# Scaling the softmax operands at eviction and negating the maxima in the reduction, in a decoder layer on one core

### Which function is being tuned?

```python
scores  = einsum('bqd,bkd->bqk', Q, K) / sqrt(256)     # Q = ln(x) Wq + bq, K = ln(x) Wk + bk
x       = x + einsum('bqk,bkd->bqd', softmax(scores), V)
sim     = einsum('bhid,bhjd->bhij', q, k) * 64 ** -0.5  # q = ln(x) WqX, k from the context
x       = x + concat_heads(softmax(sim) @ v) @ Wout + bout
probs   = softmax(ln(x) @ Wr + br);  gate = max(probs);  idx = argmax(probs)
x       = x + gate * expert[idx](ln(x))                 # at most 256 tokens for each expert
```

### Which lines change?

The factor of the self-attention softmax (PSC, 1/16) is multiplied into A when its high and low parts are evicted, and into the dot products that give the bias terms; the factor of the cross-attention softmax (P2SC, 1/8) goes into KW in the same way. The low parts of these 18 evictions become scalar_tensor_tensor (scale, then subtract) in place of tensor_tensor. The exponentials then use scale 1. Every maximum is taken with `negate=True`, so the result is already the bias. For each tile this takes out five DVE operations: three at L1169, one at L1203, one at L1240; the one at L1242 changes its form.

```diff
+            def scale_of(q):
+                return {"am": PSC, "kw": P2SC}.get(q[0], 1.0)
...
-                        a(hi, src, ACT.Copy).then_inc(Q["unit_hi"], 1)
+                        a(hi, src, ACT.Copy, scale=scale_of(q)).then_inc(Q["unit_hi"], 1)
...
-                    v.tensor_tensor(lo, src, hi.bitcast(F32), ALU.subtract).then_inc(Q["unit_lo"], 1)
+                    if scale_of(q) == 1.0:
+                        v.tensor_tensor(lo, src, hi.bitcast(F32), ALU.subtract).then_inc(Q["unit_lo"], 1)
+                    else:
+                        v.scalar_tensor_tensor(out=lo, in0=src, scalar=scale_of(q), in1=hi.bitcast(F32), op0=ALU.mult,
+                                               op1=ALU.subtract).then_inc(Q["unit_lo"], 1)
...
-                    v.tensor_tensor_reduce(prod[:, n, :], w, bias[:], 1.0, 0.0, ALU.mult, ALU.add, to).then_inc(Q["dots_done"], 1)
+                    v.tensor_tensor_reduce(prod[:, n, :], w, bias[:], PSC, 0.0, ALU.mult, ALU.add, to).then_inc(Q["dots_done"], 1)
...
-                            last = a(p2_of(t)[0][:, n * M:(n + 1) * M], bank(5 + g)[:, o:o + M], ACT.Exp, bias=nb2[:, n:n + 1], scale=P2SC,
+                            last = a(p2_of(t)[0][:, n * M:(n + 1) * M], bank(5 + g)[:, o:o + M], ACT.Exp, bias=nb2[:, n:n + 1], scale=1.0,
...
-                    a(Pr[:], BIG[:, o:o + S], ACT.Exp, bias=nb, scale=PSC, accum_out=ssum).then_inc(Q["p_done"], 1)
+                    a(Pr[:], BIG[:, o:o + S], ACT.Exp, bias=nb, scale=1.0, accum_out=ssum).then_inc(Q["p_done"], 1)
...
-                        v.tensor_reduce(mx2[:, h0:h1], bank(5 + g)[:, 0:(h1 - h0) * M].rearrange("p (h m) -> p h m", m=M), AX,
-                                        ALU.max).then_inc(Q["max2"], 1)
-                        dve.wait_ge(Q["max2"], 3 * t + g + 1)
-                        v.tensor_scalar(nb2[:, h0:h1], mx2[:, h0:h1], -P2SC, None, ALU.mult).then_inc(Q["nb2_done"], 1)
+                        v.tensor_reduce(nb2[:, h0:h1], bank(5 + g)[:, 0:(h1 - h0) * M].rearrange("p (h m) -> p h m", m=M), AX,
+                                        ALU.max, negate=True).then_inc(Q["nb2_done"], 1)
...
-                        v.tensor_reduce(mx3, lg, AX, ALU.max).then_inc(Q["mx3_done"], 1)
+                        v.tensor_reduce(nmx3, lg, AX, ALU.max, negate=True).then_inc(Q["nmx3_done"], 1)
...
-                    if live(r):
-                        dve.wait_ge(Q["mx3_done"], r + 1)
-                        v.tensor_scalar(nmx3, mx3, -1.0, None, ALU.mult).then_inc(Q["nmx3_done"], 1)
...
-                    v.tensor_reduce(mx, BIG[:, o:o + S], AX, ALU.max).then_inc(Q["s_max"], 1)
+                    v.tensor_reduce(nmx, BIG[:, o:o + S], AX, ALU.max, negate=True).then_inc(Q["s_max"], 1)
...
-                    v.tensor_tensor(sh, mx, ut, ALU.add).then_inc(Q["s_sh"], 1)
-                    dve.wait_ge(Q["s_sh"], t + 1)
-                    v.tensor_scalar(nb, sh, ut, -PSC, ALU.subtract, ALU.mult).then_inc(Q["s_nb"], 1)
+                    v.tensor_scalar(nb, nmx, ut, ut, ALU.subtract, ALU.add).then_inc(Q["s_nb"], 1)
```

More of the change, by code:

```diff
@@ L47 @@
 SLAB = 212800
+PSC = D ** -0.5
+P2SC = DH ** -0.5
 OUT_SPLIT = 6
@@ L553, in _ @@
                         unit(q)
-        PSC = D ** -0.5
-        P2SC = DH ** -0.5
         with ExitStack() as ph:
@@ L586, in build @@
             st1, mv1, r1, v1 = sm[:, 0:6], sm[:, 6:8], sm[:, 8:9], sm[:, 9:10]
-            mx, sh, nb, ssum, rs = (sm[:, c:c + 1] for c in range(10, 15))
-            mx2, nb2, ss2, rs2 = sm[:, 16:24], sm[:, 24:32], sm[:, 32:40], sm[:, 40:48]
+            nmx, nb, ssum, rs = (sm[:, c:c + 1] for c in range(10, 14))
+            nb2, ss2, rs2 = sm[:, 24:32], sm[:, 32:40], sm[:, 40:48]
             st3, r3s, v3 = sm[:, 48:54], [sm[:, c:c + 1] for c in (54, 112, 113, 114)], sm[:, 55:56]
             lg, e8, w8 = sm[:, 56:64], sm[:, 64:72], sm[:, 72:80]
-            mx3, nmx3, se, wm, slot_at = (sm[:, c:c + 1] for c in range(80, 85))
+            nmx3, se, wm, slot_at = (sm[:, c:c + 1] for c in range(81, 85))
             far, pb, q8 = sm[:, 88:96], sm[:, 96:104], sm[:, 104:112]
-            names = ("par_ld const_c g_mm g_hi g_lo s_mm s_max s_sh s_nb p_done rs_done tp_mm tp_hi tp_lo pv_mm "
+            names = ("par_ld const_c g_mm g_hi g_lo s_mm s_max s_nb p_done rs_done tp_mm tp_hi tp_lo pv_mm "
                      "x1_done st1_done mv1_done v1_done r1_done z_done zg_done zn_done xb_done zt_mm xn_hi xn_lo "
-                     "sim_mm max2 nb2_done exp2 rs2_done p2_done t2_mm t2_hi t2_lo out_mm x2_done st3_done mv3_done "
-                     "v3_done r3_done z3_done zt3_mm zt3_sb lg_mm lg_done mx3_done nmx3_done e8_done w8_done wm_done "
+                     "sim_mm nb2_done exp2 rs2_done p2_done t2_mm t2_hi t2_lo out_mm x2_done st3_done mv3_done "
+                     "v3_done r3_done z3_done zt3_mm zt3_sb lg_mm lg_done nmx3_done e8_done w8_done wm_done "
                      "oh_done gate_done rg_done cnt_mm far_done pb_done q1_done q2_done slot_done idx_done racc_done "
```

### Where does the old version spend its time?

The page is one execution under the profiler, slowest core; times in us unless marked ns, Lnnn a source line. Parts: engine busy times, 40 slices in busy tenths (PEclk is TensorE's granted clock), DMA queues, the critical chain, the costliest instruction groups (busy, mean ns, idle before and its releaser), DMA issues. The chain is left out here.

```text
span 402.6 us, 8802 instructions
## 1 busy us (share of the span) xinstructions
PE 366.3 (91%) x2697; PEld 336.9 (84%) x2697; DVE 300.5 (75%) x937; ACT 195.6 (49%) x594; POOL 181.6 (45%) x227
## 2 busy tenths in 40 slices
PE   6799997898999999999999999999999977558991
PEld 6687787786999999999999999999999876458991
DVE  4989764446767787977978878778798887734884
ACT  2756653235445543545346444464355719106950
POOL 2978550025145162461632615426245786410365
PEclk9999999899999999999999999999999999869997
DMA  7906000100000000000000019400000000006111
GB/s 175 363 31 204 10 2 9 34 0 2 0 2 13 20 25 15 14 13 26 13 13 13 13 49 350 176 10 18 13 5 15 18 5 13 19 21 214 46 62 39
DMA packets 19097, 20.95 MB, mean 52 GB/s; under 512 B 2698, under 2 KB 17453, under 8 KB 18943
## 3 DMA queue, kind: packets, MB, share of 16 engines
q1 hardware_dynamic: 16447, 16.64, 13.1%
q0 software_dynamic: 1536, 2.90, 2.1%
q10 hardware_dynamic: 1088, 1.07, 0.8%
HBM read 13.48 MB, written 8.45 MB: 54 GB/s over the span
## 5 line engine op out<-in xcount | busy, mean ns | idle before, releaser
L947 ACT ACTIVATE P<-ps,sm 128x154 f32<-128x154 f32 x120 | 44.9, 399 | 42.6 <-DVE sm L1169 42.6
L1052 POOL TENSOR_TENSOR sm<-sm,mhalf 128x1 f32<-128x1 f32 x16 | 8.8, 551 | 111.8 <-DVE sm L1207 111.8
L970 ACT ACTIVATE Pr<-ps,sm 128x1024 f32<-128x1024 f32 x16 | 17.9, 1116 | 63.5 <-DVE sm L1242 63.5
L720 PE MATMUL ps<-VWh,P2Th 128*128 (+3 forms) x150 | 43.1, 288 | 0.8 <-DVE P2Tl L1139 0.8
L720 PE MATMUL ps<-VWh,P2Tl 128*128 (+3 forms) x150 | 42.4, 283 | 0.0
L720 PE MATMUL ps<-VWl,P2Th 128*128 (+3 forms) x150 | 42.2, 282 | 0.0
L720 PE MATMUL ps<-Vh,PTh 128*128 (+1 forms) x128 | 37.4, 292 | 1.0 <-DVE PTl L1128 1.0
L720 PE MATMUL ps<-Vh,PTl 128*128 (+1 forms) x128 | 36.2, 283 | 0.0
L720 PE MATMUL ps<-Vl,PTh 128*128 (+1 forms) x128 | 36.1, 282 | 0.0
L720 PE MATMUL ps<-KWh,xnTh 128*128 (+2 forms) x96 | 34.8, 363 | 0.3 <-DVE xnTl L1266 0.3
L720 PE MATMUL ps<-KWl,xnTh 128*128 (+2 forms) x96 | 33.5, 349 | 0.0
(11 more groups left out here) (256 smaller groups left out, 1227.4 us busy)
## 6 DMA issues: line engine op xcount, KB each, us to landing
slots<-init SPq DMA_DIRECT2D x16, 130.0 KB, 2.5
xr<-in_x SPq DMA_DIRECT2D x4, 512.0 KB, 8.8
W1raw<-in_L_ffn_W SPq DMA_DIRECT2D x2, 1024.0 KB, 8.5
W2raw<-in_L_ffn_W SPq DMA_DIRECT2D x2, 1024.0 KB, 10.8
out_rows<-rec SPq DMA_DIRECT2D x14, 128.0 KB, 1.7
rec<-slots SPq DMA_DIRECT2D x4, 260.0 KB, 5.7
rec<-slots ACTq DMA_DIRECT2D x4, 260.0 KB, 5.6
wkv<-in_L_xattn_Wkv SPq DMA_DIRECT2D x2, 512.0 KB, 7.8
```

The costliest lines, as they stand in the source:

```text
L720: return nc.tensor.matmul(o, a, b, start=first, stop=last)
L947: last = a(p2_of(t)[0][:, n * M:(n + 1) * M], bank(5 + g)[:, o:o + M], ACT.Exp, bias=nb2[:, n:n + 1], scale=P2SC, accum_out=ss2[:, n:n + 1])
L970: a(Pr[:], BIG[:, o:o + S], ACT.Exp, bias=nb, scale=PSC, accum_out=ssum).then_inc(Q["p_done"], 1)
L1052: g.tensor_tensor(r1, v1, mhalf[:, 0:1], ALU.pow).then_inc(Q["r1_done"], 1)
```

### How long did it take before?

| | before |
|---|---|
| device time, median of 3 | 403.86 us (403.52 to 405.33) |
| span of the profiled execution, first to last instruction | 402.6 us |
| mean granted TensorE clock of it, as a share of full speed | 0.976 |
| PE busy | 366.3 us (91%) |
| DVE busy | 300.5 us (75%), 937 instructions |
| ACT busy | 195.6 us (49%) |
| POOL busy | 181.6 us (45%) |

### What happened to the run time?

Run time went down by 1.4%.

| | before | after |
|---|---|---|
| device time, median (lowest to highest) | 404.60 us (403.52 to 407.75) | 399.77 us (397.50 to 400.73) |
| ratio, 95% interval | | 0.9856 (0.9816 to 0.9897) |
| span of the profiled execution; its own device time | 402.6 us | 398.9 us; 400.73 us |
| mean granted TensorE clock | 0.976 | 0.973 |
| DVE busy, instructions | 300.5 us, 937 | 283.8 us, 857 |

The kernel became 1.4% faster, about 5.8 us by the ratio and 4.8 us by the medians. Lines in kernel.py moved: the reduction of the cross-attention maxima was L1166 and is L1174, and L1169 has no successor.

What follows compares the result with a forecast made beforehand. TensorE was taken to set the pace in the slots, and one chain of dependent operations the end. Terms of -3.0, -0.55, -0.4 and +0.1 us sum to -3.85 us; predicted 400.0 us, 80% range 398.6 to 402.6.

Steps and rivals of the forecast that it cites:

- A conflict over SBUF: Tail, last tile: DVE's 3.30 us operation is held up behind GpSimd's subtraction of W1lo, though it only touches SBUF.
- 3.0 us passed to the end of the tail: Last tile: TensorE's 3.00 us idle for the z3T copy behind the long operation goes, passing to the end: -3.0 us.
- 0.55 us from the drain of tile 14: Drain of tile 14: TensorE's 0.55 us idle behind the same kind of operation goes, passing to the end: -0.55 us.
- strongest counter-case: Output chain: GpSimd's subtractions stall a later SBUF operation by 3.3 us, new evictions cost setup time: 404.5 us; slower 0.04.
- Nothing for the slots: Slots: TensorE sets the pace, so fewer small DVE operations only make DVE wait longer; counted as nothing.
- 0.4 us for the fill and the router: Shorter path to first exponentials before the pipeline is full, three router-maximum negations gone in last tiles: estimated -0.4 us.
- The setup, +0.1 us: Setup: 18 evictions in another form, mostly hidden behind ScalarE, cost an estimated +0.1 us.

### Why was the prediction right, and which terms were off?

The main cause of the gain is the one forecast: one DVE operation of 170 ns, the negation of the cross-attention maxima of the last tile, had been held up for 3.30 us while GpSimd worked, on the chain that the last tile's exponentials, normalization and output hang on. With only the last tile's three negations left out (the other 77 operations in place) the kernel took 0.9920 of the time before (0.9888 to 0.9952), about 3.2 us less, where the whole change took 0.9856 (5.8 us less). With only these three put back into the changed kernel it took 402.24 us in place of 399.77. It is the larger part and not the whole: that last kernel, which still lacks the other 77 operations, took 0.9943 (0.9910 to 0.9977), about 2.3 us less than the kernel before. The intervals overlap; that the three weigh more than the 77 is read from the traces, 3.13 against 2.20 us up to the last scatter (GpSimd's write of the last tile's rows).

**A conflict over SBUF: right.** The forecast read the long operation as DVE held up behind GpSimd because it touches only SBUF. With the three negations in place but their input in PSUM, each took 0.16 us beside the same subtractions; with the input in SBUF one took 2.72 us. With the operations untouched and GpSimd's subtractions moved away, 0.17 us. The Trainium skill, page "SBUF — State Buffer", section "Who interferes with whom", says that a tensor_scalar can, if its operands allow it, take the port pair that DVE shares with GpSimd, that the second to come then waits for the first to finish, and that a tensor_reduce does not contend. These runs agree on who contends: in the kernel before a tensor_reduce from SBUF to SBUF took 0.14 us beside a GpSimd operation, and the tensor_scalar behind it 0.54 us, until that operation had ended (timeline of DVE and GpSimd).

```profile
322.29 0.14 DVE L1227 TENSOR_REDUCE sm<-sm 128x1 f32<-128x8 f32 x1
322.47 0.54 DVE L1229 TENSOR_SCALAR oh<-sm 128x8 bf16<-128x8 f32 x1
...
322.25 0.74 POOL L1054 TENSOR_TENSOR zn<-zn,g1b 128x256 f32<-128x256 f32 x1 [0.53 <-DVE zn L1213]
```

The reduction that writes the bias itself, which reads PSUM, ran at 618 ns in the median, where the plain one took 622 ns.

**3.0 us passed to the end of the tail: right, nearly to size.** TensorE's idle time before the router logits fell from 3.00 to 0.52 us. The step between the scores and the exponentials of the last tile shortened by 3.16 us, and it was still there at the last scatter.

**0.55 us from the drain of tile 14: wrong.** The negations there took 0.60 to 0.84 us, and TensorE idled 0.55 us behind them. They went, but between the end of the slots and the scores of the last tile the lead of the changed kernel (by how much earlier than in the kernel before an event starts) fell, from 1.95 to 1.19 us. DVE, now earlier, met GpSimd's work with other operations on SBUF. Timeline of DVE in the changed kernel:

```profile
307.62 0.57 DVE L1253 TENSOR_TENSOR sm<-sm 128x8 f32<-128x8 f32 x1
308.22 0.66 DVE L1255 TENSOR_TENSOR sm<-sm,oh 128x8 f32<-128x8 f32 x1
```

These two of the routing (the choice of slots in the experts' buffers) took 0.15 and 0.39 us before the change; the operation behind them that writes x2s (the residual sum after cross-attention) came later, TensorE idled 0.44 us for it, and the lead was down to 1.34 us (transposes of Pr, 311.42 against 310.08). The z operation after that, which normalizes x2s, took 1.42 us where it had taken 0.41; TensorE idled 0.73 us behind it, and the lead was 0.44 us (315.66 against 315.22). At the router logits, the place of the forecast's 0.55 us, 0.68 us came back (319.46 against 318.34). So the term itself was there, and the moved stalls took about twice as much. This is the moved stall that the forecast named as its strongest counter-case, at a place where it cost 0.76 us net and not 3.3.

**Nothing for the slots: wrong, by about 1.2 us.** The argument was that TensorE is busy 49.87 of 50.00 us there. But it was waiting, in pieces too short to be seen in that figure: up to the end of the slots the lead grew from 0.72 to 1.95 us, mostly in steps of some 0.3 us at every second tile. In the kernel before, the transposes of the cross-attention weights at 196.28 us start 0.41 us after the matmul ahead of them, where matmuls follow each other at 0.12 us; in the changed kernel 0.11 us. The list of waits in 100 to 310 us shows it on the weight load (engine line waited for: total, times, longest), not on the matmul:

```profile
PEld ps L762 <- POOL P2r L1068: 1.3, 4, 0.3
```

Timeline of TensorE at that slot in the kernel before, then in the changed one:

```profile
195.87 0.28 PE L720 MATMUL ps<-VWh,P2Tl 104*128 x1
196.28 1.09 PE L762 MATMUL ps<-ident,P 128*128 128x128 f32 x8
```

```profile
194.97 0.28 PE L728 MATMUL ps<-VWh,P2Tl 104*128 x1
195.08 1.04 PE L770 MATMUL ps<-ident,P 128*128 128x128 f32 x8
```

A matmul is shown as busy up to a modelled end 0.28 us after its start, so most of this wait counts as busy. The changed kernel with the 77 other operations put back shows none of this growth: its distance to the kernel before stays at 0.62 us from the first tile to the last of the slots. So the operations in the slots were worth something. That the wait they shortened is the one for GpSimd's normalized weights is read from this list and was not isolated; but the wait stands, with the same 1.3 us, in all three traced kernels that have the 77 operations, and in none of the three that lack them.

**0.4 us for the fill and the router: too small.** The fill (the first tiles, before the pipeline is full) alone gave 0.72 us by the third tile. From the exponentials of the last tile to the last scatter, with three negations of the router maximum on the way, another 0.56 us: 25.48 us before (283.93 - 258.45) against 24.92 after (278.99 - 254.07).

**The setup, +0.1 us: not resolved.** With the scaling at the eviction the first maximum of the scores came at 73.44 us, against 73.41 before. But in the three other traced kernels with the same setup it came at 72.77, 73.19 and 73.83 us, so one execution can't show a cost of 0.1 us.

**What the forecast did not have: the start of the expert stage.** In the traced executions 1.63 of the 4.91 us gained up to the last scatter were gone there. TensorE runs 72 warm-up matmuls before the first real one; they took 4.19 us in the execution traced before and 5.82 us in the one after (timeline, then windows with the granted clock, third from the right):

```profile
361.55 4.19 PE L128 MATMUL ps<-ones 128*128 128x128 bf16 x72
...
363.00:365.00 2.00, 2.00 (x40) 2.00 (x38) 0.56 (x3) 0.00 (x0) 0.00 (x0) 1.00 1.07 368
```

```profile
356.64 5.82 PE L130 MATMUL ps<-ones 128*128 128x128 bf16 x72
...
358.00:360.00 2.00, 2.00 (x22) 2.00 (x21) 0.39 (x2) 0.00 (x0) 0.00 (x0) 0.50 1.02 353
```

At 0.50, the 1.2 GHz level, 22 warm-ups fit into 2 us in place of 40. It isn't tied to the removed operations: the kernel with all 80 and only GpSimd's subtractions moved took 5.79 us for them, and of six traced kernels only the kernel before took under 5.7 us. TensorE had idled 1.90 us before them in the kernel before and 2.30 us after the change; in the changed kernel with the three negations put back and their input in PSUM they took 6.91 us behind an idle time of 1.90 us, but there the clock had stood at 0.50 without a break since before the pause. How often an execution of either kernel meets this isn't settled, since only one execution of each is traced; the gain in device time, 1.4%, is larger than the 3.7 us (0.9%) by which the two traced spans differ.

The forecast of 400.0 us came closer to the measured 399.77 than its sum did to the gain: 3.85 us forecast, 4.8 us by the medians and 5.8 us by the ratio measured. It started from a median of 403.86 us for the kernel before, which stood at 404.60 in the comparison, so part of the closeness is luck. And the sum came as near as it did because the misses partly cancel. In the traces, up to the last scatter: fill 0.72, slots 1.23, drain of tile 14 -0.76, the long stall 3.16, from the last exponentials on 0.56, in all 4.91 us; behind it stands what the clock takes in an execution.

### What carries over to other kernels?

Look for the maximum beside the median of a small DVE operation: 170 ns with one case of 3303 ns was here a stall behind GpSimd, and as it lay on the drain of the pipeline it was worth almost its whole length (3.13 us up to the last scatter). It goes away if the value comes straight from the operation that reads PSUM (a negating reduction cost nothing here), or if the input lies in PSUM; moving GpSimd's work away also ended it, but the work then held up other DVE operations, here two of the routing with both inputs in SBUF, and no gain could be measured (0.9990 of the time before, 0.9954 to 1.0027). And a TensorE busy of 99.7% doesn't prove that TensorE sets the pace: compare the starts of matmuls and read the waits of the weight loads as well.

### What did the runs show of the hardware that was not expected?

The long operation waited for two GpSimd subtractions, not for one. It started at 328.52, while GpSimd's indirect DMA ran (328.19 to 329.26), and ended at 331.82, after subtractions of 329.29 to 330.57 and 330.52 to 331.79; in the changed kernel with the last tile's three negations put back it went the same way, 327.88 to 330.60. Operations that came during a subtraction of the same kind were let through at its end: 315.98 to 316.58, with the subtraction ending at 316.55 and the next already at work from 316.51. Timeline of GpSimd and DVE in the kernel before:

```profile
315.27 1.28 POOL L1085 TENSOR_TENSOR W2lo<-W2raw,W2hi 128x512 fp32r<-128x512 f32 x1
315.98 0.60 DVE L1169 TENSOR_SCALAR sm<-sm 128x3 f32<-128x3 f32 x1
316.51 1.29 POOL L1085 TENSOR_TENSOR W1lo<-W1raw,W1hi 128x512 fp32r<-128x512 f32 x1
...
328.19 1.07 POOL L1074 DMA_INDIRECT slots<-rec,idx  x1 [0.71 <-issue]
329.29 1.28 POOL L1085 TENSOR_TENSOR W2lo<-W2raw,W2hi 128x512 fp32r<-128x512 f32 x1
```

The Trainium skill, page "SBUF — State Buffer", section "SBUF: two separate sides", says that whichever of the two engines starts first gets the shared pair for the whole instruction. The short stalls agree; the long one, which started 0.77 us ahead of the first subtraction and ended after the second, does not, and there the measurement decides. The indirect DMA by itself did not hold DVE up: with the subtractions moved away, the operation at 328.57 took 0.17 us while the DMA ran from 328.24 to 329.31. Why an operation that starts beside the DMA waits for both of the subtractions behind it is open.
